# An attention layer on one core: the layer-norm output h is turned by VectorE squares and HBM, and VectorE's step is put in another order

## The edit

For the first six graphs h is still turned by PE. For the other 122 graphs:

- h = Relu(rstd * x + shift) is made by ACT instead of POOL, and POOL makes the factor `shift` for it.
- DVE turns the 32 x 32 squares of h (128 x 384), four stores of the sync queue put them in their turned places in a buffer in HBM (192 KB for a graph, in 512 pieces of 384 bytes), and one more transfer of the same queue fetches them back.
- ACT rounds h_hi from the fetched tile in SBUF, and POOL instead of DVE makes h_lo.
- PE's three transposes of a graph, and their PSUM bank in the rotation, are gone.
- DVE's step has another order: statistics, mean, the squares of h, o_lo, two banks of scores, reciprocal, factors, two banks of scores, output, max_abs, the squares of the probabilities.

```diff
--- before.py
+++ after.py
...
@@ -28,11 +30,14 @@
 
-EVEN_USES = ["h_t", "qk0", "o", "qk1", "qk2", "v"]
-ODD_USES = ["av0", "av1", "h_t", "qk0", "o", "qk1", "qk2", "v"]
+EVEN_USES = ["qk0", "o", "qk1", "qk2", "v"]
+ODD_USES = ["av0", "av1", "qk0", "o", "qk1", "qk2", "v"]
 USES = [(0, name) for name in EVEN_USES] + [(1, name) for name in ODD_USES]
-AHEAD = {"av0": -5, "av1": -4, "h_t": 4, "o": -5, "v": 2}
+AHEAD = {"av0": -5, "av1": -4, "o": -5, "v": 2}
+
+H_BY_PE = 6
 
 BY_PE = 3
...
@@ -105,8 +110,13 @@
         var_eps = sb("var_eps", [RING, 1])
         minus_mean = sb("minus_mean", [RING, 1])
         rstd = sb("rstd", [RING, 1])
-
-        h_rows = sb("h_rows", [2, width])
+        shift = sb("shift", [RING, 1])
+        h_rows = sb("h_rows", [H_RING, width])
+
+        h_turned = sb("h_turned", [2, squares, tiles, SQUARE])
+        h_moved = sb("h_moved", [2, squares, tiles, SQUARE])
         h_hi = sb("h_hi", [2, tiles, PAIR, nodes], F32R)
         h_lo = sb("h_lo", [2, tiles, PAIR, nodes], F32R)
         qk_t = sb("qk_t", [2, qk_tiles, PAIR, nodes])
...
@@ -224,6 +238,32 @@
         def channels(n, c):
             return slice(c * 128, (c + 1) * 128) if n in "qk" else slice(0, width)
+        def h_bank(graph):
+            return ps_scores[graph] if graph < 4 else in_bank(graph - 4, "o")
+        def h_landed(graph, ring):
+            return DMA * ((graph - H_BY_PE) // ring + 1)
+        def h_place(graph, ring):
+            return (graph - H_BY_PE) % ring
+        def wait_for_h_lo(eng, graph):
+            if graph < H_BY_PE:
+                eng.wait_ge(s_h_lo, graph + 1)
+            else:
+                eng.wait_ge(s_h_rest, graph - H_BY_PE + 1)
+        def h_part(part, graph):
+            return part[:, graph // PAIR % 2, :, graph % PAIR, :]
+        def h_part_squares(part, graph):
+            return h_part(part, graph).rearrange("p t (i n) -> p t i n", i=squares)
+        def moved_squares(graph):
+            return h_moved[:, h_place(graph, 2), :, :, :].rearrange("p i t n -> p t i n")
         def av_bank(graph):
@@ -265,14 +305,38 @@
                         "a j h n -> a j (h n)")).then_inc(s_aside[place], DMA)
             def step(s):
+                if there(s + 6):
+                    put_h_aside(s + 6)
+                if there(s + 5) and s + 5 >= H_BY_PE:
+                    fetch_h(s + 5)
                 if there(s + 3):
                     load_adj(s + 3)
+                if there(s - 1):
+                    put_aside(s - 1)
                 if there(s - 5):
                     store(s - 5)
                 if there(s + 10):
                     load_x(s + 10)
-                if there(s - 1):
-                    put_aside(s - 1)
+            def put_h_aside(graph):
+                n = h_place(graph, ASIDE_RING)
+                sp.wait_ge(s_h_turned, graph - H_BY_PE + 1)
+                if graph - ASIDE_RING >= H_BY_PE:
+                    sp.wait_ge(s_h_moved[h_place(graph - ASIDE_RING, 2)], h_landed(graph - ASIDE_RING, 2))
+                places = h_aside[n].rearrange("(j a) (i f) -> i a j f", j=squares, i=squares)
+                for i in range(squares):
+                    sp.dma_start(places[i], h_turned[i * SQUARE:(i + 1) * SQUARE, h_place(graph, 2), :, :, :
+                                                     ].rearrange("a j t n -> a j (t n)")).then_inc(s_h_aside[n], DMA)
+            def fetch_h(graph):
+                n = h_place(graph, ASIDE_RING)
+                sp.wait_ge(s_h_aside[n], squares * h_landed(graph, ASIDE_RING))
+                if graph - 2 >= H_BY_PE:
+                    sp.wait_ge(s_h_rest, graph - 2 - H_BY_PE + 1)
+                sp.dma_start(h_moved[:, h_place(graph, 2), :, :, :].rearrange("p i t n -> p (i t n)"),
+                             h_aside[n]).then_inc(s_h_moved[h_place(graph, 2)], DMA)
             def fetch_last(graph):
@@ -323,17 +387,28 @@
             def root_of_h(graph):
                 place = graph % RING
-                pool.wait_ge(s_small, 3 * graph + 2)
+                pool.wait_ge(s_small, 4 * graph + 2)
                 nc.gpsimd.tensor_tensor(rstd[:, place, :], var_eps[:, place, :], minus_half[:],
                                         ALU.pow).then_inc(s_small, 1)
-            def make_h(graph):
-                pool.wait_ge(s_small, 3 * graph + 3)
-
-                wait(pool, s_h_t, graph - 1)
-                nc.gpsimd.tensor_scalar(h_rows[:, graph % 2, :], x_in[:, graph % X_RING, :],
+            def shift_of_h(graph):
+                place = graph % RING
+                pool.wait_ge(s_small, 4 * graph + 3)
+                nc.gpsimd.tensor_tensor(shift[:, place, :], minus_mean[:, place, :], rstd[:, place, :],
+                                        ALU.mult).then_inc(s_small, 1)
+            def make_first_h(graph):
+                pool.wait_ge(s_small, 4 * graph + 3)
+                wait(pool, s_h_t, graph - H_RING + 1)
+                nc.gpsimd.tensor_scalar(h_rows[:, graph % H_RING, :], x_in[:, graph % X_RING, :],
                                         minus_mean[:, graph % RING, :], rstd[:, graph % RING, :],
                                         ALU.add, ALU.mult).then_inc(s_h, 1)
+            def rest_of_h(graph):
+                pool.wait_ge(s_h_hi, graph + 1)
+                nc.gpsimd.tensor_tensor(h_part_squares(h_lo, graph), moved_squares(graph),
+                                        h_part_squares(h_hi, graph).bitcast(F32), ALU.subtract).then_inc(s_h_rest, 1)
             def add_bo(graph):
                 if graph == 0:
@@ -370,14 +445,15 @@
             def step(s):
                 if there(s - 1):
                     normalise(s - 1)
-                if there(s + 6):
-                    scale_of_h(s + 6)
-                if there(s + 5):
-                    make_h(s + 5)
-                if there(s + 6):
-                    root_of_h(s + 6)
+                if there(s + 7):
+                    scale_of_h(s + 7)
+                    root_of_h(s + 7)
+                if there(s + 4) and s + 4 >= H_BY_PE:
+                    rest_of_h(s + 4)
                 if there(s - 2):
                     add_bo(s - 2)
+                if there(s + 7):
+                    shift_of_h(s + 7)
                 if there(s + 1):
                     bias_v(s + 1)
...
@@ -662,15 +737,35 @@
                 nc.scalar.activation(w_hi[n][:, :, channels(n, c)], w_full[n][:, :, channels(n, c)], ACT.Copy,
                                      scale=scale if n == "q" else 1.0).then_inc(s_w_hi, 1)
-            def round_h(s):
-                graph = s + AHEAD["h_t"]
+            def round_h(graph):
                 first = first_of(graph)
-                act.wait_ge(s_h_t, graph + 1)
+                if graph < H_BY_PE:
+                    act.wait_ge(s_h_t, graph + 1)
+                else:
+                    act.wait_ge(s_h_moved[h_place(graph, 2)], h_landed(graph, 2))
                 wait(act, s_qk, tiles * (first - PAIR))
                 wait(act, s_v, first - PAIR)
-                nc.scalar.activation(h_hi[:, graph // PAIR % 2, :, graph % PAIR, :],
-                                     by_tile(in_bank(s, "h_t")), ACT.Relu).then_inc(s_h_hi, 1)
+                if graph < H_BY_PE:
+                    nc.scalar.activation(h_part(h_hi, graph),
+                                         by_tile(h_bank(graph)), ACT.Relu).then_inc(s_h_hi, 1)
+                else:
+                    nc.scalar.activation(h_part_squares(h_hi, graph), moved_squares(graph),
+                                         ACT.Relu).then_inc(s_h_hi, 1)
+            def make_h(graph):
+                place = graph % RING
+                act.wait_ge(s_small, 4 * graph + 4)
+                if graph - H_RING >= H_BY_PE:
+                    act.wait_ge(s_h_turned, graph - H_RING - H_BY_PE + 1)
+                else:
+                    act.wait_ge(s_h_t, graph - H_RING + 1)
+                if graph == H_BY_PE:
+                    act.wait_ge(s_h, graph)
+                nc.scalar.activation(h_rows[:, graph % H_RING, :], x_in[:, graph % X_RING, :], ACT.Relu,
+                                     scale=rstd[:, place, :], bias=shift[:, place, :]).then_inc(s_h, 1)
             def copy_qk(s, n):
                 first = first_of(s) + PAIR
@@ -774,6 +869,8 @@
                 pair_ahead = there(first_of(s) + PAIR)
                 if there(s - 1):
                     exponentials(s - 1, (11,))
+                if s >= 0 and there(s + 6):
+                    make_h(s + 6)
                 if s % 2 == 0 and there(s - 3):
                     fetch(s - 3)
                 if s % 2 and there(s - 5):
...
@@ -847,13 +944,23 @@
                 wait(dve, s_h, graph - RING + 1)
                 nc.vector.bn_aggr(mean_var[:, place, :], bn_parts[:, place, :]).then_inc(s_stats, 1)
-            def rest_of_h(s):
-                graph = s + AHEAD["h_t"]
```

(119 more changed lines are left out.)

## What the kernel has to compute

```python
h = jnp.maximum(_layernorm(x, axis=-1), 0.0)
q = (h @ Wq.T).reshape(B, N, 12, 32)          # k alike; v = h @ Wv.T + bv
a = jnp.einsum('bnhd,bmhd->bhnm', q, k) * 384 ** -0.5 + adj[:, None, :, :]
pad_mask = jnp.all(a == 0, axis=-1)           # such rows get no attention
a = nan_to_num(softmax(where(pad_mask[..., None], -inf, a)))
o = jnp.einsum('bhnm,bmhd->bnhd', a, v).reshape(B, N, 384)
out = x + o @ Wo.T + bo
```

## The kernel as it stood

| | |
|---|---|
| time of 3 runs, median (lowest to highest) | 1113.95 us (1113.77 to 1114.33) |
| profiled execution, its own time; its span | 1114.1 us; 1112.3 us |
| busy share PE, DVE, ACT, POOL | 98%, 95%, 80%, 74% |
| the chain that ended last, by engine | PE 94%, ACT 3%, DVE 2% |
| DMA queue 1: packets, MB, share of 16 engines' span | 129328, 160.62, 44.7% |
| DMA queue 10: packets, MB, share | 17856, 97.53, 28.6% |
| granted PE clock | 0.998 of full speed |
| ACT's exponentials waiting for DVE's scores | 107.5 us in 127 waits |
| ACT's rounding of h waiting for PE's transposes | 78.8 us in 121 waits |
| DVE's o_lo waiting for ACT's o_hi | 14.6 us in 60 waits |
| DVE's reciprocal waiting for ACT's last exponential | 7.1 us in 32 waits |

### One profiled run, no edit

The page is one execution under the profiler, slowest core; times in us unless marked ns, Lnnn a source line. Parts: engine busy times, 40 slices in busy tenths (PEclk is TensorE's granted clock), DMA queues, the critical chain, the costliest instruction groups (busy, mean ns, idle before and its releaser), DMA issues.

```text
span 1112.3 us, 37846 instructions
## 1 busy us (share of the span) xinstructions
PE 1091.3 (98%) x12324; PEld 1025.3 (92%) x12324; DVE 1055.4 (95%) x4235; ACT 886.7 (80%) x3858; POOL 827.9 (74%) x1159
## 2 busy tenths in 40 slices
PE   6899999999999999999999999999999999999998
PEld 5789999999999999999999999999999999999996
DVE  5899999999999999999999999999999999999986
ACT  4787887887887888788788888878878878887875
POOL 5677877877877877877777778778778778778754
PEclk9999999999999999999999999999999999999999
DMA  5377787787777777877877877877877877778764
GB/s 188 94 240 232 237 266 227 244 261 224 254 253 227 258 241 231 258 245 226 268 235 224 269 228 234 267 230 237 264 223 250 257 226 255 247 228 256 226 201 142
DMA packets 147379, 260.56 MB, mean 234 GB/s; under 512 B 16240, under 2 KB 131184, under 8 KB 147184
## 3 DMA queue, kind: packets, MB, share of 16 engines
q1 hardware_dynamic: 129328, 160.62, 44.7%
q10 hardware_dynamic: 17856, 97.53, 28.6%
HBM read 134.61 MB, written 123.47 MB: 232 GB/s over the span
## 4 chain that ended last, share of the span: by engine, by line
PE 94%; ACT 3%; DVE 2%; issue 1%; POOL 1%; DMA 0%; ACTq 0%; POOLq 0%
PE ps_turn L445 70%; PE ps_scores L496 10%; PE ps_turn L507 8%; PE ps_turn L458 5%; ACT probs L708 2%; DVE scores L867 1%; ACT qk_t L681 0%; POOL h_rows L334 0%; DMA x_in<-in_x 0%; PE ps_turn L614 0%; PE ps_scores L458 0%; PE ps_scores L445 0%; POOL rstd L327 0%; ACT attn_t L736 0%; DVE h_lo L854 0%
## 5 line engine op out<-in xcount | busy, mean ns | idle before, releaser
L708 ACT ACTIVATE probs<-scores,minus_max 128x128 f32<-128x128 f32 x1536 | 597.7, 394 | 107.5 <-DVE minus_max L867 107.5
L350 POOL TENSOR_TENSOR probs<-probs,factor 128x512 f32<-128x512 f32 x381 | 386.2, 1042 | 263.1 <-DVE factor L900 263.1
L867 DVE CUSTOM_DVE_ANT_0 scores<-ps_scores,adj_in 128x128 f32<-128x128 f32 x1536 | 334.5, 286 | 4.4 <-PE ps_scores L496 3.7
L708 ACT ACTIVATION_READ_ACCUMULATOR probs<-scores,minus_max 128x1 f32 x1536 | 294.8, 192 | 0.0
L885 DVE STREAM_TRANSPOSE turned<-probs 128x1536 f32<-128x1536 f32 x125 | 221.8, 1774 | 0.4 <-POOL probs L350 0.4
L876 DVE TENSOR_REDUCE max_abs<-scores 128x12 f32<-128x1536 f32 x128 | 221.7, 1732 | 0.0
L445 PE MATMUL ps_turn<-h_hi,w_k_hi 128*128 128x256 f32 x576 | 167.8, 291 | 4.8 <-DVE h_lo L854 3.2
L445 PE MATMUL ps_turn<-h_hi,w_q_hi 128*128 128x256 f32 x576 | 167.2, 290 | 4.0 <-DVE h_lo L854 4.0
L445 PE MATMUL ps_turn<-h_hi,w_q_lo 128*128 128x256 f32 x576 | 162.6, 282 | 0.0
L445 PE MATMUL ps_turn<-h_lo,w_q_hi 128*128 128x256 f32 x576 | 162.5, 282 | 0.0
L445 PE MATMUL ps_turn<-h_lo,w_k_hi 128*128 128x256 f32 x576 | 162.2, 282 | 0.0
(11 more groups left out here) (86 smaller groups left out, 2374.0 us busy)
## 6 DMA issues: line engine op xcount, KB each, us to landing
aside<-turned SPq DMA_DIRECT2D x500, 192.0 KB, 4.9
attn_t<-aside ACTq DMA_DIRECT2D x124, 768.0 KB, 5.9
x_in<-in_x SPq DMA_DIRECT2D x128, 192.0 KB, 6.3
out_rows_dram<-out_rows SPq DMA_DIRECT2D x128, 192.0 KB, 4.3
adj_in<-in_adj SPq DMA_DIRECT2D x128, 64.0 KB, 5.4
turned<-aside SPq DMA_DIRECT2D x1, 768.0 KB, 5.4
w_q<-in_L_gnn_Wq SPq DMA_DIRECT2D x1, 576.0 KB, 5.3
w_k<-in_L_gnn_Wk SPq DMA_DIRECT2D x1, 576.0 KB, 6.4
```

Source lines behind the costliest of these rows:

```text
L350: nc.gpsimd.tensor_tensor(probs[:, b, of, :], probs[:, b, of, :], factor[:, b, of].unsqueeze(2).to_broadcast([128, quads, nodes]), ALU.mul ...
L708: last = nc.scalar.activation(probs[:, b, h, :], scores[:, b, h // quads, h % quads, :], ACT.Exp, scale=-1.0, bias=minus_max[:, b, h // qu ...
L867: last = nc.vector.tensor_tensor_reduce(out=scores[:, graph % 2, t, j, :], in0=ps_scores[j][:, t * nodes:(t + 1) * nodes], in1=adj_in[:, p ...
```

## Timing with the edit

Change in run time: +13.2%.

| | before | changed |
|---|---|---|
| median (lowest to highest) | 1114.06 us (1113.77 to 1114.33) | 1260.9 us (1259.66 to 1262.42) |
| ratio to before, 95% interval | 1 | 1.132 (1.1307 to 1.1334) |
| busy share PE, DVE, ACT, POOL | 98%, 95%, 80%, 74% | 87%, 85%, 76%, 70% |

The change costs 147 us. Every engine's share of the span fell, so it is a wait that grew. From the page of the changed kernel: the line of busy times, the two big queues, the shares of the chain that ended last (the chain is followed back from the last instruction, at each step to what released it; before, 94% of it was PE), and two groups of the new way of h.

What follows compares the result with a forecast made beforehand. A loop of ACT and DVE was to bound the kernel at 8.43 to 8.46 us a step against PE's 8.41; +0.02 to +0.05 us a step, 2 to 6 us, gave 1117 us, range 1086 to 1136 us.

Steps and rivals of the forecast that it cites:

- the sum of the forecast, 2 to 6 us: Whole kernel: the loop of ACT and DVE outgrows PE's step by 0.02 to 0.05 us, 2 to 6 us in all.
- one loop, of ACT and DVE: Exponentials, copies and scores on ACT and DVE: 8.32 us a step on average before, 8.43 to 8.46 us after.
- PE's 0.30 us a step turn into waiting: Three transposes leave 122 PE steps, 0.30 us each; PE alone could end 37 us earlier, but would wait instead.
- 9.0 and 7.8 to 7.9: Loop of ACT and DVE after the change: about 9.0 us in odd steps, 7.8 to 7.9 us in even ones.
- 0.49 us: ACT's making of h, added to the loop of ACT and DVE, taken to last like the rounding of h.
- a quarter of the big transpose, 0.44 us: DVE's squares of h, added to the loop of ACT and DVE: a quarter of 1774 ns, 0.44 us.
- 5.44, 0.83 and 1.27 us and 0.95 more in odd steps: Loop before: exponentials and copies 5.44; reciprocal, statistics, factors, mean 0.83; two banks of scores 1.27; o_lo about 0.95 us.
- DVE's own work was to shrink hardly: DVE: squares of h replace h_lo, and statistics and mean no longer fill each other's gaps; no separate size given.
- The 47 MB more, about 13 points: DMA engines, 73% busy in two queues: 47 MB more in small pieces, about 13 points, lengthens landings and only hurts.
- the strongest way to the other side: Waits that PE ends were already in the ACT and DVE loop: it closes at 8.2 us, kernel 1088 us; faster 0.38.

## Looking back

### Why the prediction was wrong

**The main cause: POOL closes a loop that the prediction did not look for.** The changed kernel took 1260.9 us against 1114.06, a ratio of 1.132 (1.1307 to 1.1334), where 1117 us was forecast. The loop goes through three engines: factors on DVE, POOL's normalising of the probabilities (3.04 us), mean and rstd, h_lo (0.97), x_bo (x plus the output bias, 0.97), the shift, then ACT's h, DVE's squares of h, two banks of scores, the reciprocal and the next factors. Two steps of it take 19.28 us in the chain of waits, 9.64 us a step against 8.41 before, and 1.23 us in 122 steps is 150 us. The step that failed is the sum of the forecast, 2 to 6 us: it went by one loop, of ACT and DVE, and put ACT's wait for POOL's shift at nothing without a reason. ACT's h waited 103.3 us for it, in 119 waits. With only the 0.19 us shift moved ahead of h_lo and x_bo the kernel took 1198.75 us, 62 us less. With the factors put back to the head of DVE's step, and no other work changed, it took 1160.12 us in its one timed run, 101 us less. Either is enough to take POOL out of the chain (1% and 0%) and to bring ACT's wait for the shift to 0.6 and 0.3 us.

**The loop needs both parts of the change.** The new order alone, with h still turned by PE, took 1111.17 us; the new way of h alone, with the old order, 1160.12 us; both together 1260.9, so that 103 us belong to their meeting. The order puts the factors behind the squares of h; the way of h puts the squares of h behind POOL's shift, which stands behind the work that the factors release. The old order lets the factors go before the squares of h, and the same late shift then has more than a step of time. Not all of the 103 us go with POOL's loop: with the shift moved 62 of them go, with the fetch of h ahead of its stores 22 more, and some 19 stay.

**"PE's 0.30 us a step turn into waiting": no gain reached the end, but that PE had 0.30 us a step to give is not borne out.** PE's busy share fell from 98% to 87% because the span grew. Its busy time rose from 1091.3 to 1100.6 us, although 366 of its matmuls are gone (12324 before, 11958 after). With the old order of DVE's step it was 1080.1 us, 11 us less than before and not 37. Why so little of PE's busy time went is not shown.

**"A loop of ACT and DVE is nearly as long as PE's step, and ACT's h and the squares of h lengthen it to 8.43 to 8.46 us": the right kind of limit, but not the one that ruled, and sized too small.** It can be seen where POOL's loop is open: with the old order of DVE's step, two steps take 17.45 us, 8.73 us a step, 9.20 us the odd and 8.25 us the even one, where 9.0 and 7.8 to 7.9 were forecast. Two terms were too small. ACT's h was put at 0.49 us, the time of the rounding of h out of PSUM, and takes 0.709 us in the changed kernel (with the old order 0.61 us of it in the chain). The squares of h were put at a quarter of the big transpose, 0.44 us, and take 0.577 us. Two widths give an estimate of the reason for the second: a straight line through 1769 ns for 1536 columns and 577 ns for 384 has 1.03 ns a column and about 180 ns that do not shrink with the tile, so a quarter of the tile is not a quarter of the time.

The Trainium skill, "ScalarE: Activation LUTs", section "What ACT_TABLE_LOAD costs", says that each scale or bias given as a pointer to a column costs an ACTIVATE about 93 ns more than an immediate. The trace of the changed kernel agrees: ACT's h has two such operands and takes 710 ns in the median, the rounding of h from SBUF has none, the same width and 526 ns, a difference of 184 ns. By the skill's figure the estimate is 2 x 93 = 186 ns.

The working had gaps of its own. The terms named for the loop before, 5.44, 0.83 and 1.27 us and 0.95 more in odd steps, add up to 7.54 and 8.49 us, and not to the 7.9 and 8.8 that were used. The trace before holds the rest between the engines: the reciprocal starts at 569.87, 0.14 us after the block's end, and the next exponential at 573.28, 1.44 us and not 1.27 after the first of the scores at 571.84, which makes 7.85 and 8.80 us. And 0.49 + 0.44 us in place of 0.83 lift the even step by 0.10, to 7.95 us; with 9.0 in the odd step that is 8.48 us a step and about 1122 us, still inside the range. DVE's own work was to shrink hardly: its busy time grew from 1055.4 to 1076.8 us, and was 1052.5 us with the old order.

**"The 47 MB more, about 13 points, lengthen landings and can only hurt": as load they cost next to nothing.** They are 48 MB. The same transfers added to the kernel before gave 1114.56 us, a ratio of 1.0014 (1.0004 to 1.0025), though queue 1 rose by 15.4 points, queues 1 and 10 together from 73% to 88% of the engines' span, and the fetched probabilities landed in 6.5 us in the median instead of 5.9. What hurts is where a transfer stands among others. With the shift moved ahead of h_lo and x_bo, ACT waited 107.4 us for fetched h; with the fetch of h issued ahead of the stores as well, 14.1 us, and the kernel took 1176.26 us instead of 1198.75. The Trainium skill, "Perfetto Trace Analysis", section "Identifying the Most-Contended Engine", warns that occupancy misleads for the 16 DMA engines. This run agrees: 88% occupied, no loss worth the name.

**The range.** It reached to 1136 us because both sides were worked out from one loop and its small errors. A loop left out was no part of it, nor of the strongest way to the other side. Slower had the largest chance, 0.50, and slower it was; but it was given for 0.02 to 0.05 us a step in the loop of ACT and DVE, and not for the 1.23 us that POOL's loop cost, so the right side is luck as far as the changed kernel goes.

**What stays open.** The 46 us of the new way of h with the old order are read from its chain, 39 us as a longer loop of ACT and DVE, beside 28.4 us of waits for fetched h that may overlap with it; no run isolates them. The run that moved ACT's h and the squares of h out of that loop took 1173.82 us, slower and not faster. Its sync queue stood 83.1 us for late landings of h's stores, so it does not decide whether the longer loop or the added work as such costs the 46 us. In the kernel with the shift moved and the fetch of h first, 1176.26 us, DVE waited 53.6 us in 56 waits for x, against 4.1 us with the old order; in the changed kernel it waited 35.7 us in 41 waits, and from 100 to 300 us fetches of x and PE were 26% of the chain. The load of x stands last in the sync queue's step, and no run moved it, so what it costs is not shown.

### What to carry to other kernels

When a change gives an engine new work between two others, write the fixed order of every engine into one row and follow each semaphore once around: a loop that comes back one step later is as long as all that stands on it, also on an engine that is 70% busy. Place a small result that others wait for (here 0.19 us of shift) directly behind its own inputs, ahead of big work that nobody on the loop needs. Test two parts of a change one by one before judging either: here the order alone gained 3 us, the way of h alone cost 46 us, and 103 us more came from their meeting.

### What the runs showed of the hardware

- Transfers added to a kernel that waits for none of them, stores in 384-byte pieces and fetches of 192 KB, brought the two queues to 88% of the 16 engines' span and 277 GB/s, for 0.14% of time; if all of queue 1's rise by 15.4 points of 16 x 1112.3 us is put down to its 87840 added packets, that is an estimate of about 31 ns each.
- The same landing time matters or not by who waits: the fetch of h landed in 3.6 us in the median and 7.5 us at most in the changed kernel, where its reader waited 2.7 us in all, and in 3.7 and 8.2 us with the shift moved ahead of h_lo and x_bo, where its reader waited 107.4 us.
- DVE's transposes by 32 x 32 squares of 128 x 384 took 577 ns and of 128 x 1536 took 1769 ns; an ACTIVATE of 128 x 384 took 492 ns from PSUM and 526 ns in the median from SBUF, both with no scale or bias given, and 710 ns from SBUF with scale and bias in columns.
